# A four-layer transformer chain on one core: load order at the start, and three small operations between VectorE and GpSimd

**Trace summary.** The page is one execution under the profiler, slowest core; times in us unless marked ns, Lnnn a source line. Parts: engine busy times, 40 slices in busy tenths (PEclk is TensorE's granted clock), DMA queues, the critical chain, the costliest instruction groups (busy, mean ns, idle before and its releaser), DMA issues.

```text
span 639.5 us, 12646 instructions
## 1 busy us (share of the span) xinstructions
PE 489.0 (76%) x4745; PEld 299.4 (47%) x4745; DVE 450.4 (70%) x1395; ACT 265.6 (42%) x450; POOL 171.9 (27%) x277
## 2 busy tenths in 40 slices
PE   0688989899988888878888778786867815746787
PEld 0547766556534344444456435453443503323455
DVE  1444436767877757675529369978999899999933
ACT  0123232264676667655774744342522103313321
POOL 0100033113532223332222532252424112222120
PEclk9958888699999899998989959667867657568689
DMA  8250014303443444241340551044121300000000
GB/s 338 59 166 1 1 35 106 58 3 100 106 102 95 101 101 100 75 108 42 79 101 3 149 131 24 2 108 91 53 51 34 75 1 2 2 0 2 1 9 17
DMA packets 42105, 42.12 MB, mean 66 GB/s; under 512 B 3747, under 2 KB 38970, under 8 KB 39614
## 3 DMA queue, kind: packets, MB, share of 16 engines
q1 hardware_dynamic: 41326, 36.66, 24.2%
q10 hardware_dynamic: 720, 4.66, 1.8%
HBM read 24.68 MB, written 16.26 MB: 64 GB/s over the span
## 4 chain that ended last, share of the span: by engine, by line
PE 44%; DVE 38%; ACT 7%; DMA 4%; issue 4%; POOL 1%; SPq 1%; POOLq 0%; ACTq 0%; DVEq 0%
PE single L785 7%; DVE rowmax L1212 7%; DVE s L1247 6%; DVE m L1240 5%; DVE s L1265 5%; PE single L569 5%; DVE m L1260 5%; PE pair L669 4%; ACT PT L991 4%; PE pair L868 3%; PE pair L681 3%; PE pair L851 2%; PE pair L724 2%; PE pair L738 2%; DMA row_vectors<-in_rows 2%
## 5 line engine op out<-in xcount | busy, mean ns | idle before, releaser
L991 ACT ACTIVATE PT<-pair 128x1024 f32<-128x1024 f32 x136 | 137.1, 1024 | 85.9 <-PE pair L840 66.4
L1212 DVE TENSOR_REDUCE rowmax<-pair 128x4 f32<-128x1024 f32 x96 | 113.1, 1219 | 34.5 <-PE pair L724 34.1
L785 PE MATMUL single<-PT,V 128*9 128x256 f32 x1024 | 75.3, 414 | 7.4 <-ACT PT L991 6.1
L1372 POOL TENSOR_SCALAR mask<-s 128x1024 bf16<-128x1024 f32 x32 | 33.5, 1048 | 115.1 <-DVE s L1265 96.5
L1316 POOL TENSOR_TENSOR rstd<-ve,minus_half 128x2 f32<-128x2 f32 x36 | 25.6, 712 | 104.5 <-DVE ve L1073 103.7
L1240 DVE MAX8 m<-pair 128x8 f32<-128x256 f32 x128 | 45.3, 416 | 10.8 <-PE pair L820 10.5
L559 PE MATMUL single<-ident,natural 128*128 128x128 f32 x112 | 25.7, 314 | 35.4 <-DVE natural L1083 30.8
L1247 DVE MATCH_REPLACE8 s<-m,pair 128x256 f32<-128x256 f32 x128 | 51.5, 414 | 0.0
L1265 DVE MATCH_REPLACE8 s<-m,s 128x256 f32<-128x256 f32 x128 | 50.9, 408 | 0.0
L1260 DVE MAX8 m<-s 128x8 f32<-128x256 f32 x128 | 44.7, 410 | 0.0
L903 ACT CAST negmax<-single 16x256 bf16<-16x256 f32 (+1 forms) x48 | 17.1, 356 | 60.5 <-PE single L770 60.5
(11 more groups left out here) (161 smaller groups left out, 932.7 us busy)
## 6 DMA issues: line engine op xcount, KB each, us to landing
arena<-parts_scratch SPq DMA_DIRECT2D x40, 384.0 KB, 5.3
parts_scratch<-arena SPq DMA_DIRECT2D x40, 192.0 KB, 2.3
parts_scratch<-arena SPq DMA_DIRECT2D x40, 128.0 KB, 1.9
parts_scratch<-arena SPq DMA_DIRECT2D x40, 64.0 KB, 1.7
weights<-in_mats ACTq DMA_DIRECT2D x1, 1664.0 KB, 7.5
weights<-in_mats ACTq DMA_DIRECT2D x1, 1412.5 KB, 10.5
weights<-in_mats SPq DMA_DIRECT2D x1, 1280.0 KB, 6.3
gates<-gates_scratch SPq DMA_DIRECT2D x4, 320.0 KB, 7.3
```

The costliest lines, as they stand in the source:

```text
L785: mm = pe.matmul(single(out_key)[VQ * c:VQ * c + VC, 0:T], V[s][:, k * H + h, :], PT[e][:, c % 2, k, :], start=(k == 0), stop=(k == NT - 1 ...
L991: nc.scalar.activation(PT[e][:, :, :, :].rearrange("p a b t -> p a (b t)"), pair(key)[:, :, :], ACT.Exp, scale=SCALE).then_inc(pair_done(k ...
L1212: nc.vector.tensor_reduce(maxima_of(s, a, j // n)[:, :, :, j % n].rearrange("q t p -> q p t"), pair(key)[:, :, :].rearrange("q p (t k) -> ...
```

**Timings so far.**

| | before |
|---|---|
| median of 3 runs | 640.38 us (632.48 to 648.41) |
| profiled execution, its own time | 641.39 us |
| its span in the trace | 639.5 us |
| granted TensorE clock, mean share of full speed | 0.84 |
| PE busy | 489.0 us (76%) |
| DVE busy | 450.4 us (70%) |
| ACT busy | 265.6 us (42%) |
| POOL busy | 171.9 us (27%) |

**Reference program.**

```python
def _layer_norm(x):                 # nine per sequence
    mu = mean(x); var = mean((x - mu)**2)
    return (x - mu) * rsqrt(var + EPS)

# layer 0: softmax attention to the context, then
h = silu(combined @ e_w1 + e_b1);  g = sigmoid(silu(combined @ gate_w1) @ gate_w2)
x = x + g * (sum(expert_out * router_probs) @ out_w + out_b)
# layer 1: x + cross attention
# layer 2: self attention, cross attention, gelu MLP
# layer 3: window attention, top-16 cross attention, swiglu MLP
top_s, top_i = top_k(scores, 16)    # per query and head, of 256 keys
attn = softmax(top_s);  o = attn @ gathered_v
```

**Patch.** The loads are put in another order, and ScalarE's queue waits for the first sequence's x and context before it loads the two big groups "mod" and "l0". The preparations on VectorE become steps of its list, behind the first norm. Three operations go from VectorE to GpSimd: variance plus epsilon, the negation of the top-16 maxima, and 1 + tanh of layer 0. All the digit strings of ORDERS and HOMES are new; the one for VectorE is shown.

```diff
-    steps = norm(LN_L0) + [("l0_qkv",)] + [("products",)] * (s == 0)
+    steps = norm(LN_L0) + [("conds",), ("idents",), ("rows",)] * (s == 0) + [("l0_qkv",)] + [("products",)] * (s == 0)
...
     "dve":
-        "00121233000001111000022122101001011122120000332030003213311122211130130003222233232221000011000103233223233331"
-        "11101111000223223323222000101000011332332323323000101111111000222232232233010111331331210322032303022121000301"
-        "3323101002031030300002002123211310101110320313132102201101113333223333123131231322231323312222133323222332232",
+        "01002130203112211220222112121222131313030100332222322322003111331311021122020333300330331222211221220000000012"
+        "11122121113333222202222103030111333333222211110020202130100011333221333301110030333212121200000000333132122232"
+        "32232121210221002023232010101131231113203212101221112333033110303033333330330001000031013030103001001313030000"
+        "00",
...
             load_x(0)
+            sp.dma_start(ident[:, :], ins["ident"]).then_inc(ident_loaded, 16)
+            load_context(0)
             sp.dma_start(cond_all[:, :], ins["cond_all"]).then_inc(conds_loaded, 16)
-            sp.dma_start(ident[:, :], ins["ident"]).then_inc(ident_loaded, 16)
-            sp.dma_start(cols[:, :], ins["cols"]).then_inc(cols_loaded, 16)
             sp.dma_start(rowf[0][:, :], ins["rows"]).then_inc(rows_loaded, 16)
-            load_context(0)
...
-            load_matrices("early", "mod", "l0")
+            load_matrices("early")
+            act.dma_start(cols[:, :], ins["cols"]).then_inc(cols_loaded, 16)
+            act.wait_ge(S["x_loaded"][0], 16)
+            act.wait_ge(S["c_loaded"][0], 32)
+            load_matrices("mod", "l0")
...
                 last.then_inc(S["norm_step"][s], 1)
-                dve.wait_ge(S["norm_step"][s], 3 * n + 2)
-                nc.vector.tensor_scalar(ve[s][:, n % 2, :], mv[s][:, n % 2, :, 1], EPS[n], None, ALU.add).then_inc(S["norm_step"][s], 1)
...
-                dve.wait_ge(S["tanh0_done"][s], half + 1)
-                nc.vector.tensor_scalar(th0[s][:, 0:n, :], th0[s][:, 0:n, :], 1.0, None, ALU.add).then_inc(S["l0_step"][s], 1)
-                dve.wait_ge(S["l0_step"][s], 9 + half)
+                dve.wait_ge(S["tanh0_raised"][s], half + 1)
...
-                nc.vector.tensor_scalar(maxima_of(s, A_3C, j // n)[:, :, :, j % n].rearrange("q t p -> q p t"),
-                                        m8[b][:, 0, :, 0].rearrange("q (p t) -> q p t", p=2), -1.0, None, ALU.mult).then_inc(top_step[b], 1)
...
             def inverse_root(s, n):
-                pool.wait_ge(S["norm_step"][s], 3 * n + 3)
+                pool.wait_ge(S["norm_step"][s], 2 * n + 2)
+                nc.gpsimd.tensor_scalar(ve[s][:, n % 2, :], mv[s][:, n % 2, :, 1], EPS[n], None, ALU.add).then_inc(S["eps_added"][s], 1)
+                pool.wait_ge(S["eps_added"][s], n + 1)
                 nc.gpsimd.tensor_tensor(rstd[s][:, n % 2, :], ve[s][:, n % 2, :], minus_half[:, :], ALU.pow).then_inc(S["rstd_done"][s], 1)
...
+            def top_maxima(s, j):
+                n = GROUP[A_3C]
+                b, k = tops[s, "top", j]
+                pool.wait_ge(top_step[b], 3 * k + 2)
+                nc.gpsimd.tensor_scalar(maxima_of(s, A_3C, j // n)[:, :, :, j % n].rearrange("q t p -> q p t"),
+                                        m8[b][:, 0, :, 0].rearrange("q (p t) -> q p t", p=2), -1.0, None, ALU.mult)\
+                    .then_inc(S["maxima_negated"][s], 1)
+
+            def l0_tanh_raised(s, half):
+                n = min(4, 7 - 4 * half)
+                pool.wait_ge(S["tanh0_done"][s], half + 1)
+                nc.gpsimd.tensor_scalar(th0[s][:, 0:n, :], th0[s][:, 0:n, :], 1.0, None, ALU.add).then_inc(S["tanh0_raised"][s], 1)
```

More of the change, by code:

```diff
@@ L103, in attention @@
             for j in range(HP):
-                steps.append(("top", j))
+                steps += [("top", j), ("top_max", j)]
                 if j % 2 == 1:
@@ L149 @@
              "l0_gate", "qkv", "v", "maxT", "scores_T", "windows_T", "top_T", "values", "window_values", "out_turn", "gelu", "swiglu"}
-DVE_STEPS = {"stats", "apply", "products", "l0_scores", "l0_normalise", "l0_router", "l0_router_norm", "l0_hidden", "l0_experts",
+DVE_STEPS = {"conds", "idents", "rows", "stats", "apply", "products", "l0_scores", "l0_normalise", "l0_router", "l0_router_norm", "l0_hidden", "l0_experts",
              "l0_out", "scores", "windows", "top", "rest", "out_natural", "project", "mlp2", "swiglu", "swiglu_up", "mlp3"}
-POOL_STEPS = {"stats", "project", "mlp2", "mlp3", "max_parts", "qkv", "split1", "split2", "ones_rows", "rest"}
+POOL_STEPS = {"stats", "l0_hidden", "top_max", "project", "mlp2", "mlp3", "max_parts", "qkv", "split1", "split2", "ones_rows", "rest"}
 SP_STEPS = {"qkv", "split1", "split2", "stack_read", "maxT", "store"}
@@ L157 @@
     "pe":
[L158 to L162, removed]
@@ L163 @@
-        "33222133313232322212331333223322233222323322232",
+        "00121212022121222211122112231232113132033131322102203222320203222332112213222212202111132312021101310212211300"
+        "33311011133313310022231213033222322133122221300002222200222002031211012233300113111232200110031311011031131003"
+        "20221201022212020132221231220332122123332331200233323233233331231123101020301312002002033110000111013001131113"
+        "21000122100121203331031202013310332302333231233303133212100020333000003300310023211031003220112211001203221031"
@@ L164 @@
+        "20203200221211020322330223131223230303110232312121101113100323220011120103311000330331111103330013331333303303"
+        "33330031310000033000100010003130010003003000000",
     "act":
-        "00121002010100100121010112320200113212112330230032003000200000130222301131101003311112111313222312220222221212"
-        "00102000000032002032330133311333303300131113111121331322122122202222200020101002100030002033322303301133310330"
-        "30131123111111122132301322200222102102220320112102033033333333212123313111301230300120011223230032002000003202"
@@ L168 @@
-        "1332013331131100333112121111311313313223221331233222333332232232223322",
+        "00121212221212212211212132321133230313130103320022232322222222012332010131121221100111113100313033231332122213"
+        "22222022223023331003222011301001011301130113001012102212222021221322120023333233333323213320223000011131011031"
+        "01113000211001220120213102033233330331231321233303000031031002011211002032103202302211102023223322323030102312"
+        "1111303232001101010033111110330013333333333303100030010010033000000000",
@@ L173 @@
+        "11122121113333222202222103030111333333222211110020202130100011333221333301110030333212121200000000333132122232"
+        "32232121210221002023232010101131231113203212101221112333033110303033333330330001000031013030103001001313030000"
+        "00",
     "pool":
-        "01230120000011111030012222211000023322333010111233322211000002323330100111132230222111000002322303330113120101"
-        "13300022112220003211002033110103330000223113221201110331213332210111333233321312332232332221332232",
+        "01231222112222213101113232233103311302222300330002121110001221222333322201131113000212202220113333322310033000"
@@ L176 @@
+        "12121121202003121222232322223123213222021112322320101110010131111230213313011111233333311103033300303333330333"
+        "0000000001013030000000013000",
     "sp":
-        "00001111001222210000232333010111323221210000232333001113132222110002020333033111130000121222020211103133303132"
-        "2221313323013323232132",
+        "22221111221333132222303002021111001212223333223111013000102220213333223030001121212020112233323111132301000103"
+        "3303123130000330000130",
 }
@@ L181 @@
     "pair":
-        "00220222012122102120100122102101212101210012012021102020120120102120121210102102010212012102102121021201021001"
-        "01201102120201201201210201201021020021002121010010210021202000210120120201201201210211001202102102002012020122"
-        "1021001202001002011211201010210221120212121201200220121110000020020202210220012201220221001000101",
+        "00202111202021010102102102021121010202120021012010121022012010121201021020120201021201201201201210202102201202"
+        "11012120210212102121022021201012010102201022222012010210210212012202120121121021022120221022020201202012002012"
+        "0112002102012102220022021221202120202002011202102011201121000122101212121121012212221012102020002",
     "single":
-        "00101101010100101011101010101010100011011001010011010111100110101001011011011010011011001101010011001010101011"
-        "01010010110010010110101010000110101101001001000011010010110000101011110011011101011010010101001111001011011010"
-        "100001001010000010111100010001001111100001100001111110010001",
+        "00101010010101100110010101010010110100100111101010001001101001011010101111001011100100100011001001011110010100"
```

(52 more changed lines are left out.)

**Forecast.** Bounds: a load wait at the start, VectorE late. Gains of 6 (start), 8 (saturated stretch), 5 (other moved work, net) and 5 (order) make 24 us, minus 6 for TensorE: 18 us off 640.38, so 622 us, range 602 to 640.

**Outcome.** Run time went up by 2.4%.

| | before | after |
|---|---|---|
| median | 640.93 us (4 runs, 632.48 to 648.41) | 651.88 us (4 runs, 648.69 to 654.76) |
| ratio after / before | | 1.0243 (95%: 1.0188 to 1.0298) |
| profiled execution, its own time | 641.39 us | 654.76 us |
| its span in the trace | 639.5 us | 652.7 us |
| granted TensorE clock, mean | 0.84 | 0.82 |

The account below looks back on a forecast made before the run.

Parts of the forecast that it names:

- 1 + tanh was counted as 5.8 us taken off VectorE: Layer 0: part of 23.2 us leaving VectorE; of these, 15 us outside the saturated stretch, less slower norms, count 5 us.
- The order was counted as 5 us gained: Step order on all engines: 5 us gained, since it still ends in one long run of top-16 steps.
- strongest way to the other side: New order keeps VectorE waiting for scores before the late stretch; last two sequences' top-16 work ends 30 us later, about 654 us.
- The earlier start was counted as 6 us: Kernel start: first norm 6 to 8 us earlier, ahead of the row vectors; 6 us kept, as "mod" matrices load later.
- Epsilon was charged with 4 us: Norms: GpSimd's small operation at 0.72 us against VectorE's 0.300, 0.4 us for each of a sequence's nine norms, 4 us lost.
- The 6 us taken off for TensorE as the next limit: Whole kernel: 6 us of the gain lost because TensorE becomes the limit once VectorE is relieved.
- The 8 us from VectorE's saturated stretch: Late run: work leaving busy VectorE counts in full, nearly all negations about 6 us and a few epsilons about 2 us.

**Why the prediction was wrong.**

The forecast was 622 us, faster by 18 us, with a chance of 0.09 for slower by over 2%; the kernel got slower by 2.4% (651.88 us against 640.93, ratio 1.0243). The main cause is 1 + tanh of layer 0 on GpSimd. Put back alone in the changed kernel, it leaves 644.81 us, ratio 1.0052 (0.9998 to 1.0106); moved there alone, in the kernel before, it makes 653.45 us, ratio 1.0174 (1.0105 to 1.0243). The second cause is the new order: alone it makes 650.04 us, ratio 1.0230 (1.0159 to 1.0300). With both put back, the rest of the change is a gain: 629.0 us, ratio 0.9856 (0.9793 to 0.9919). By itself the order costs as much as 1 + tanh; the latter is called the main cause because its return alone takes the loss away, while with the old order alone put back most of it stays: 649.38 us, ratio 1.0171 (1.0115 to 1.0226). The parts don't simply add: with 1 + tanh on GpSimd, the old order (1.0171) and the new one (1.0243) differ by less than their intervals; with it on VectorE, they are at 0.9856 and 1.0052.

- **The step that failed first: 1 + tanh was counted as 5.8 us taken off VectorE, and its price on GpSimd was not in the sum.** It is no side work: ScalarE's tanh comes before it, VectorE's product behind it, and the second half's tanh waits for the first half's product. It takes 2.78 us for 128x1024 where VectorE took 0.69, and with the smaller half 3.5 us more in each sequence, 13.8 us for four. Moved alone it cost 11 us by the ratio (7 to 16 us). VectorE takes all sequences from one list, so a delay of one holds up the others: at the product it waited 32.0 us for GpSimd, where before it waited 18.4 us for ScalarE. The Trainium skill, GPSIMD Engine Reference, section 4.1 (Engine selection), sends elementwise work to VectorE and adds that operations of one input are "roughly line-rate" on GpSimd. By the second half of this the move would have been cheap; the traces here don't agree for this operation, 2.78 us against 0.69 us with one input.

- **The order was counted as 5 us gained, on the ground that it still ends in one long run of top-16 steps.** Alone it measured +2.3%. The sequence that goes first does come sooner (its first row maxima of layer 1 at 97 us against 108), but the one that goes last starts its top-16 steps at 549 us against 518, and from the first such step of any sequence to the end VectorE is idle for 42.6 us (280 us, of which it is busy 237.4) against 31.7 us (265 us, busy 233.3). The prediction named the order as its strongest way to the other side: VectorE waiting for scores ahead of the late stretch, and the last top-16 work ending 30 us later, for 654 us. The wait came, 52.0 us for scores instead of 34.1; the late end did not. The last sequence starts 31 us later, but the last top-16 step ends at 611 us instead of 608, since before two sequences shared the late stretch and now the last one has it nearly alone. So the measured 651.88 us lie near that 654 by luck: the main cause was not in it.

- **The earlier start was counted as 6 us.** Of the first norm this is true: it starts at 4 us instead of 17. In the changed kernel, however, the list puts the norms of the other sequences ahead of the split of the row vectors; VectorE waits 13.7 us for their x, and TensorE's first big products start at 30.67 us instead of 26.17. Besides, the new order leads with sequence 2, not with the one whose inputs come first. In the old order the split comes early and the products start at 23.62 us, but their first 28 take 6.11 us instead of 3.12, and they end at 35.98 us against 35.55.

- **Epsilon was charged with 4 us, at 0.72 us an operation on GpSimd.** That price was read from the power -1/2, another operation. Epsilon takes 0.228 us there against 0.300 on VectorE (medians 0.224 and 0.169): the move costs less than 0.1 us a norm, not 0.4.

- **The 6 us taken off for TensorE as the next limit were not called for.** From 500 to 600 us of the changed kernel VectorE is busy 95.06 us and TensorE 62.14; with both causes put back they are at 94.61 and 60.15.

- **The 8 us from VectorE's saturated stretch came out about right.** With the new order on both sides, the kernel with the new loads, and with epsilon and the negation on GpSimd, runs level with the one without them up to the first top-16 step (369 and 368 us); from there VectorE is busy 229.4 us instead of 237.4, and the kernel is 6 us ahead at the end of the traces (641.0 against 647.0 us of span; the ratios are 1.0052 and 1.0230). In the old order the gain of the same three, loads included, is 1.4%, 9 us.

What stays open: which of the strings makes the order slow; how much of its loss is TensorE's clock (the mean granted clock was 0.80 to 0.83 in the five runs of the order alone, 0.84 to 0.87 in fifteen of the kernel before); and how much of the 1.4% in the old order is the loads' and how much the two small operations' (the traces of that kernel and of the one before are 4 us apart at the first row maxima of layer 1, of which 1 us stands already at the end of the big products, and 12 us at the last sequence's first top-16 step, which speaks for the second).

**What to carry to other kernels.**

An operation that is taken off the busiest engine has to be priced on the engine that gets it, at its own size, and a price taken from another operation of that engine can mislead: here 0.72 us was three times too much for epsilon, and would have been far too little for 1 + tanh. Ask for each move whether the operation has slack or lies between two engines that wait for it; here the two small ones, with the new loads, gave 1.4%, and the one on the path took more than that back. When an order of steps is new, follow the last chain through it to its end, not the first: here the first came 11 us sooner and the whole ended later.

**What the runs showed of the hardware.**

GpSimd's time for one-input operations differs by more than their size. 128x1024 from float32 to float32 in place, with one addition (1 + tanh), took 2.78 us; 128x1024 from float32 to bfloat16 with a product and a sum (the top-16 mask) took 1.05 us in the same runs. VectorE in GpSimd's way is not the reason: the first 1 + tanh in the kernel with this move alone took 2.79 us while VectorE stood idle for 6.98 us, waiting for it. Which of the output's type, the place and the operations makes the difference was not tried. Very small ones, 128x2 and 128x4, take 0.23 us there, as on VectorE (0.21 to 0.30 us).

VectorE's 0.69 us for the 128x1024 sum is less than the 1.22 us that it took for a 128x1024 operation with two inputs, one of them in PSUM (1 + tanh times the gate in the last layer, before). The Trainium skill, VectorE: DVE Perf Modes, gives `tensor_scalar` on float32 in SBUF twice the base rate (section The perf-mode tier table), and no more than the base rate to float32 with an operand in PSUM (section Why PSUM operands drop a tier). The two durations here are in a ratio of 1.8, not 2, which fits this if each holds some fixed time; that was not measured.

The same 28 products at the start took 3.12 us in one execution and about twice that in others: 6.11 us after a wait of TensorE of 3.85 us, 6.11 us after one of 2.39 us, and 5.77 us with TensorE at work just ahead of them, as where they took 3.12. So the wait alone does not explain it; what does was not found.
